# A new order of work in the token mixer, with the values added in the PSUM banks, and the top-k list made on 128 partitions

## The edit

In the mixer the value projection is no longer made with q, k and gate into a bank of its own. `w_v` is negated once in the setup, and four matmuls a step add `-v` for chunk `r` into the `KST` columns of `rec_banks` ahead of the read of the state, so that the bank then holds `stored - v`; `beta_pair` carries the other sign. With it the copy `v4` on ScalarE and the subtraction `rhs_f` on VectorE are gone, and the transposed input is kept for 8 chunks. The lists of the engines are put in another order: on TensorE the z product comes ahead of q, k and gate, the sum of squares ahead of delta, the output's sum of squares between the two halves of delta, and the transposes of `h2` ahead of the add; on VectorE the norm of q and k comes ahead of `d_diag`, whose halves have a decay step between them; on ScalarE the norm of the next chunk and the `h2T` copy stand ahead of the state's copies, and the gate's last two steps behind `inv_norm`; on GpSimd `og` goes ahead of `h`. `dec` and `gam` wait for `alpha0` and `start0` and no more for `beta_copied`.

In the experts the scores lie as 128 partitions of 512: the first half of each pair's tokens on partitions 0 to 63, the second on 64 to 127. The rounds run over both halves at once. The first half's list is transposed as it stands, the second half's reversed (`back`), and an elementwise comparison of the two gives the union's best 128; the rest of the list is merged once more for the late list. One round that stood ahead of the first list's copy now stands elsewhere, two rounds instead of three follow it, later jobs take three or two in turn, and the late list is made one job earlier.

```diff
@@ -383,6 +383,12 @@
                             pool.tensor_tensor(out=o_r[:, 1, :].rearrange("p (u i) -> p u i", i=C), in0=os[:],
                                                in1=g8, op=ALU.mult) \
                                 .then_inc(M["og1_done"], 1)
+                        if act_on(o):
+                            wait(pool, "rms_done", o)
+                            wait(pool, "og1_done", o)
+                            wait(pool, "y_done", o - 2)
+                            pool.tensor_tensor(out=og[:, ko % 2].rearrange("p g t -> p (g t)"), in0=o_r[:, 1, :],
+                                               in1=o_r[:, 0, :], op=ALU.mult).then_inc(M["og_done"], 1)
                         if act_on(n):
                             wait(pool, "xn_done", n)
...
@@ -467,7 +467,7 @@
                             act.activation(o_sq[:].rearrange("p (u c) -> p u c", c=C), os[:], ACT.Square,
                                            bias=zero[:]).then_inc(M["osq_done"], 1)
                         if act_on(c):
-                            wait(act, "proj_done", c)
+                            wait(act, "qk_done", c)
                             wait(act, "inv_done", c - 1)
                             act.activation(sqk[:].rearrange("p m t -> p (m t)"), qkbank[:, :], ACT.Square,
                                            bias=zero[:]).then_inc(M["sq_done"], 1)
@@ -476,36 +476,10 @@
                             act.activation(u32[:], w32[:], ACT.Exp, bias=zero[:]).then_inc(M["expz_done"], 1)
                         if act_on(c):
 
+                            wait(act, "proj_done", c)
                             wait(act, "gate_done", c - 1)
                             act.activation(sig[:, 0, :], vgbank[:, E:2 * E], ACT.Exp, scale=-1.0, bias=zero[:]) \
                                 .then_inc(M["gate_e"], 1)
-                            wait(act, "gate_e", c)
-                            act.activation(sig[:, 1, :], sig[:, 0, :], ACT.Ln, bias=one[:]).then_inc(M["gate_l"], 1)
-                            wait(act, "gate_l", c)
-                            act.activation(sig[:, 2, :], sig[:, 1, :], ACT.Exp, scale=-1.0, bias=zero[:]) \
-                                .then_inc(M["gate_s"], 1)
-                        if act_on(c):
-                            wait(act, "rhsf_done", c - 4, 2)
-                            act.activation(v4[:, kc_].rearrange("p u t -> p (u t)"), vgbank[:, 0:E], ACT.Copy) \
-                                .then_inc(M["vcopy_done"], 1)
-                        if act_on(n):
-
-                            wait(act, "mean_done", n)
-                            wait(act, "xn_done", n - 1)
-                            act.activation(rstd[:, 1:2], mv[:, 1:2], ACT.Ln, bias=eps_ln[:]).then_inc(M["ln_rstd"], 1)
-                            wait(act, "ln_rstd", n)
-                            act.activation(rstd[:, 0:1], rstd[:, 1:2], ACT.Exp, scale=-0.5, bias=zero[:]) \
-                                .then_inc(M["rstd_done"], 1)
-                            wait(act, "rstd_done", n)
-
-                            act.activation(rstd[:, 2:3], mv[:, 0:1], ACT.Copy, scale=rstd[:, 0:1]) \
-                                .then_inc(M["shift"], 1)
-                            wait(act, "shift", n)
-                            act.activation(rstd[:, 3:4], rstd[:, 2:3], ACT.Copy, scale=-1.0).then_inc(M["neg_shift"], 1)
-                            wait(act, "neg_shift", n)
-                            wait(act, "h_done", n - 1)
-                            act.activation(xn[:], x4[:, k, :], ACT.Identity, scale=rstd[:, 0:1], bias=rstd[:, 3:4]) \
-                                .then_inc(M["xn_done"], 1)
                         if act_on(c):
 
                             wait(act, "ss_done", c)
...
@@ -515,6 +489,12 @@
                             wait(act, "q_done", c - 1)
                             act.activation(inv_norm[:], sqk[:], ACT.Exp, scale=-0.5, bias=zero[:]) \
                                 .then_inc(M["inv_done"], 1)
+                        if act_on(c):
+                            wait(act, "gate_e", c)
+                            act.activation(sig[:, 1, :], sig[:, 0, :], ACT.Ln, bias=one[:]).then_inc(M["gate_l"], 1)
+                            wait(act, "gate_l", c)
+                            act.activation(sig[:, 2, :], sig[:, 1, :], ACT.Exp, scale=-1.0, bias=zero[:]) \
+                                .then_inc(M["gate_s"], 1)
                         if act_on(c):
                             wait(act, "k_done", c)
                             wait(act, "kturn_done", c - 2)
@@ -532,6 +512,29 @@
                             wait(act, "lnms_done", o)
                             act.activation(o_r[:, 0, :], o_sq[:], ACT.Exp, scale=-0.5, bias=zero[:]) \
                                 .then_inc(M["rms_done"], 1)
+                        if act_on(n):
+
+                            wait(act, "mean_done", n)
+                            wait(act, "xn_done", n - 1)
+                            act.activation(rstd[:, 1:2], mv[:, 1:2], ACT.Ln, bias=eps_ln[:]).then_inc(M["ln_rstd"], 1)
+                            wait(act, "ln_rstd", n)
+                            act.activation(rstd[:, 0:1], rstd[:, 1:2], ACT.Exp, scale=-0.5, bias=zero[:]) \
+                                .then_inc(M["rstd_done"], 1)
+                            wait(act, "rstd_done", n)
+
+                            act.activation(rstd[:, 2:3], mv[:, 0:1], ACT.Copy, scale=rstd[:, 0:1]) \
+                                .then_inc(M["shift"], 1)
+                            wait(act, "shift", n)
+                            act.activation(rstd[:, 3:4], rstd[:, 2:3], ACT.Copy, scale=-1.0).then_inc(M["neg_shift"], 1)
+                            wait(act, "neg_shift", n)
+                            wait(act, "h_done", n - 1)
+                            act.activation(xn[:], x4[:, k, :], ACT.Identity, scale=rstd[:, 0:1], bias=rstd[:, 3:4]) \
+                                .then_inc(M["xn_done"], 1)
...
@@ -583,7 +581,7 @@
                             act.activation(beta_neg[:, kc_ % 2], ab[:, 1], ACT.Copy, scale=-1.0) \
                                 .then_inc(M["bneg_done"], 1)
                             wait(act, "rpair_done", c - 4, 2)
-                            pair(beta_pair4[:, kc_], ab[:, 1]).then_inc(M["beta_copied"], 1)
+                            pair(beta_pair4[:, kc_], ab[:, 1], neg_side).then_inc(M["beta_copied"], 1)
...
                         link(v.tensor_scalar(xr2[:, 1, :], xr2[:, 1, :], 0.25, None, ALU.max))
                         link(v.scalar_tensor_tensor(out=mod[:, m, :], in0=xr2[:, 0, :], scalar=-1.0,
                                                     in1=xr2[:, 1, :], op0=ALU.add, op1=ALU.mult))
...
@@ -743,29 +743,33 @@
                                 if solving and row + part // 2 < end:
                                     solve_row(even, row + part // 2, part % 2 == 1)
 
-                        def rows_and_decays(place, part0, j0, j1):
+                        def rows_and_decays(place, part0, j0, j1, rest=True):
 
                             for j in range(j0, j1):
                                 if act_on(c):
                                     decay_step(base, j)
                                 rows(place, part0 + j - j0, part0 + j - j0 + 1)
-                            rows(place, part0 + j1 - j0, 2 * C)
+                            if rest:
+                                rows(place, part0 + j1 - j0, 2 * C)
+
+                        def spread_delta(h_):
+
+                            if act_on(r):
+                                wait(v, "delta_mm", *half(r, h_))
+                                wait(v, "add_mm", *half(r - 1, h_))
+                                v.tensor_tensor(out=d_diag[:, units(h_)], in0=bcast(d_units[h_][:, 0:HU].unsqueeze(2), [P, HU, HP, C]),
+                                                in1=bcast(head_mask[:].unsqueeze(1).unsqueeze(3), [P, HU, HP, C]),
+                                                op=ALU.mult).then_inc(M["ddiag_done"], 1)
 
                         base = c * DECAY if act_on(c) else None
                         if act_on(r):
 
                             for h_ in range(2):
                                 wait(v, "read_mm", *half(r, h_))
-                                wait(v, "vcopy_done", r)
                                 wait(v, "beta_copied", r)
-                                wait(v, "rpair_done", *half(r - 1, h_))
-                                v.tensor_tensor(out=rhs_f[:, units(h_)], in0=v4[:, kr, units(h_)], in1=banked(h_, KST),
-                                                op=ALU.subtract).then_inc(M["rhsf_done"], 1)
-                            for h_ in range(2):
-                                wait(v, "rhsf_done", *half(r, h_))
                                 wait(v, "rturn_done", *half(r - 1, h_))
                                 v.tensor_tensor(out=r_pair[:, units(h_)],
```

(214 more changed lines are left out.)

100 lines of the change are left out of this document (58 added, 42 removed).

## The computation

```python
h = _layernorm(x) * (1 + ca) + sa
x = x + ga * attn(h)              # the token mixer
h = _layernorm(x) * (1 + cb) + sb
x = x + gb * ffn(h)               # routed experts

def attn(x):                      # 16 heads of 16
    q = l2norm(x @ Wq) / 4;  k = l2norm(x @ Wk);  v = x @ Wv
    alpha = exp(-exp(A_log) * softplus(x @ Walpha + dt_bias));  beta = sigmoid(x @ Wbeta)
    for t in range(1024):         # a state of 16x16 for each batch and head
        state = alpha[t] * state
        delta = beta[t] * (v[t] - state @ k[t])
        state = state + outer(delta, k[t])
        o[t] = state @ q[t]
    return (rms_norm(o) * rms_w * silu(x @ Wgate)) @ Wout

def ffn(x):                       # 8 experts, hidden 1024
    scores = softmax(x @ router_w.T)
    gate, idx = top_k(scores by (batch, expert) over the 1024 tokens, 257)
    y = gelu(x[idx] @ w1 + b1) @ w2 + b2
    return zeros.at[idx].add(y * gate)
```

## The kernel as it stood

| what | before |
|---|---|
| time, median of 3 | 2631.51 us (2631.2 to 2638.75) |
| the profiled execution | 2636.3 us |
| its span | 2634.6 us |
| TensorE matmul busy | 2305.8 us (88%) |
| VectorE busy | 1913.9 us (73%) |
| ScalarE busy | 1325.2 us (50%) |
| GpSimd busy | 984.5 us (37%) |

### One profiled run, no edit

How to read it: one execution, slowest core, us unless ns; L and a number is a source line. 1 busy time by engine, 2 the same in 40 slices (tenths; PEclk the granted TensorE clock), 3 DMA queues, 4 the chain that set the end, 5 groups by cost and what they waited for, 6 DMA issues and landing times. The chain is left out here.

```text
span 2634.6 us, 53367 instructions
## 1 busy us (share of the span) xinstructions
PE 2305.8 (88%) x18493; PEld 2181.9 (83%) x18493; DVE 1913.9 (73%) x5034; ACT 1325.2 (50%) x3500; POOL 984.5 (37%) x1072
## 2 busy tenths in 40 slices
PE   3589999999999999999999998733899999999998
PEld 2488888888888888888888888723899999999997
DVE  2478888888888888888888888669945555555543
ACT  2336555556555555555555555232444544544543
POOL 2223333333333334333343343232354444444443
PEclk7789999999999999899999999866999999999999
DMA  1022122122122112212212212121223323323222
GB/s 55 13 39 43 41 48 42 41 48 43 41 42 47 42 40 49 44 37 50 41 39 51 40 40 47 30 92 52 33 49 73 78 45 75 78 42 77 46 41 29
DMA packets 346618, 125.59 MB, mean 48 GB/s; under 512 B 280928, under 2 KB 339760, under 8 KB 346224
## 3 DMA queue, kind: packets, MB, share of 16 engines
q1 hardware_dynamic: 321264, 88.48, 15.0%
q0 software_dynamic: 25088, 33.70, 7.9%
HBM read 54.69 MB, written 33.88 MB: 34 GB/s over the span
## 5 line engine op out<-in xcount | busy, mean ns | idle before, releaser
L1629 POOL DMA_INDIRECT out_dram<-ys,row_col x128 | 213.2, 1666 | 395.3 <-DVE ys L1356 375.4
L1069 PE MATMUL gram<-mk,k_diag 128*128 128x96 f32 (+2 forms) x2048 | 269.3, 296 | 49.2 <-DMA k_diag<-k_pair 49.2
L1069 PEld LDWEIGHTS gram<-mk,k_diag 128*128 128x128 f32 x2048 | 262.2, 211 | 56.5 <-DMA k_diag<-k_pair 56.5
L1020 PEld LDWEIGHTS rec_banks<-ap,d_diag 128*128 128x128 f32 x2048 | 233.8, 192 | 75.1 <-issue 74.7
L1497 PE MATMUL bank<-w_hi,act_hi 128*128 128x256 f32 x1024 | 288.2, 281 | 0.0
L1499 PE MATMUL bank<-w_hi,act_lo 128*128 128x256 f32 x1024 | 288.1, 281 | 0.0
L1498 PE MATMUL bank<-w_lo,act_hi 128*128 128x256 f32 x1024 | 288.0, 281 | 0.0
L1020 PE MATMUL rec_banks<-ap,d_diag 128*128 128x96 f32 x2048 | 241.7, 276 | 52.3 <-DVE d_diag L816 52.3
L1328 DVE TENSOR_TENSOR act_lo<-act_full,act_hi 128x512 fp32r<-128x512 f32 x256 | 173.4, 689 | 111.6 <-ACT act_hi L1452 110.8
L960 PE MATMUL rec_banks<-mk,s_diag 128*128 128x96 f32 x2048 | 238.9, 275 | 1.6 <-DVE s_diag L243 1.6
L960 PEld LDWEIGHTS rec_banks<-mk,s_diag 128*128 128x128 f32 x2048 | 235.1, 193 | 1.7 <-issue 1.7
(11 more groups left out here) (257 smaller groups left out, 6703.6 us busy)
## 6 DMA issues: line engine op xcount, KB each, us to landing
k_diag<-k_pair SPq DMA_DIRECT2D x256, 64.0 KB, 2.3
t_diag<-t_pair SPq DMA_DIRECT2D x128, 128.0 KB, 3.6
w_raw<-in_L_ffn_w_dram SPq DMA_DIRECT2D x16, 1024.0 KB
x<-in_L_attn_x_dram SPq DMA_DIRECT2D x64, 128.0 KB
xr<-in_L_attn_x_dram SPq DMA_DIRECT2D x64, 128.0 KB
out_dram<-x SPq DMA_DIRECT2D x64, 128.0 KB
h_rows<-h SPq DMA_DIRECT2D x64, 128.0 KB
tok<-h_rows,row_col POOLq DMA_INDIRECT x128, 2.8
```

The lines of the kernel that those rows point to most:

```text
L1020: ins = pe.matmul(twice(h_, j), d_diag[:, u].rearrange("p g i -> p (g i)"), repeated(moving), start=False, stop=True, skip_group_check=True)
L1069: ins = pe.matmul(window(gram, u, U), k_diag2[:, kc_ % 2, u].rearrange("p g i -> p (g i)"), window(keys, u, U), start=True, stop=True)
L1629: pool.indirect_dma_start(out_rows, bass.IndirectOffsetOnAxis(ap=row_col[:, t, pair:pair + 1], axis=0), ys[:, q % RING, i, :], None, compu ...
```

## Expected

It took TensorE to set the mixer's pace. From 2631.5 us it took off 126 us (90 mixer, 26 between the blocks, 9.5 late list), giving 2505 us, between 2460 and 2575 us.

## On the chip

The edit saved 4.7% of the run time.

| what | before | changed |
|---|---|---|
| time, median | 2631.36 us (2630.73 to 2638.75, 4 runs) | 2510.24 us (2507.32 to 2512.66, 4 runs) |
| ratio to before, 95% interval | | 0.9533 (0.9513 to 0.9554) |
| span of the profiled execution | 2634.6 us | 2510.9 us |
| start of the experts' first transpose on TensorE | 1747.72 us | 1656.60 us |
| start of the first product of expert job 1 | 1823.72 us | 1704.29 us |

The changed kernel is 121 us faster. By the two starts and the two spans in the traces, the mixer gave 91.1 us, the stretch from its end to the first expert product 28.3 us (76.0 to 47.7 us), and the expert jobs 4.3 us (810.9 to 806.6 us).

What follows compares the result with a forecast made beforehand.

Steps and rivals of the forecast that it cites:

- the mixer: The mixer's 64 steps: TensorE's waits come to about 109 us, of which five sixths, 90 us, were estimated to go.
- the way to the first expert product: Between the blocks: 48 passes 0.53 us shorter each, 25 us; with one round gone and reversing and merging added, 26 us less.
- the late list: In the experts: TensorE's 9.5 us wait for this list should go, as it now comes from cheaper rounds.
- the largest term: In the mixer: the new order of the lists takes away waits of TensorE, 90 us of about 109 us.
- three places only: TensorE's mixer waits over 1,000 us: `d_diag` 35.3 us, `k_diag` transfer 17.9 us, bank of the `h` transposes 15.2 us.
- The first list: Top-k between the blocks, 16 rounds of three passes: 512 columns for 1,024 save 25 us, 26 us with the other changes.
- The strongest counter case: State's round in the mixer: TensorE waits 2.7 us a step for `s_diag`, was 1.7; about 2660 us; slower by over 0.3%: 0.05.

## Review

### Why the prediction was right, and where its account was wrong

It gave 2505 us (2460 to 2575) and the kernel took 2510.24 us. The parts were 90 us for the mixer, 26 us for the way to the first expert product and 9.5 us for the late list. The sum held. But the step that gave the largest term, waits taken away by a new order, named the wrong cause, and that its 90 us met the measured 91 to 94 us is in good part luck.

**The mixer: the size right, the account of it wrong.** The prediction said that TensorE stood still at three places only, 68.4 us in 1,000, that the new order of the lists would take these waits away, worth 109 us over 64 steps, and that five sixths of that, 90 us, would stay. The changed mixer beside the experts of before gave 94 us. Three things in the account differ from the runs.

- There were four waits, not three: one of 12.5 us in 1,000 in front of the output product was left out.
- The waits did not fall by five sixths. They were 80.9 us in 1,000 before and 59.4 us after, 2.0 and 1.4 us a step, which is some 40 us over 64 steps. The wait for `d_diag`, which was counted as going, grew from 35.3 us in 40 steps to 53.8 us in 42; the three others went. The other half of the gain lies in the time in which TensorE is counted as busy, 23.0 and 22.3 us a step. About 0.24 us a step of it are products that ran at a low clock before, as told below; what the rest consists of is not shown.
- The order is only about 35 us. With the values in the banks alone, every list in its old order, the kernel took 2579.18 us, 56 us less by ratio. The prediction named the two `rhs_f` as leaving the state's round, but gave this part no time of its own. It is also this part that took the waits: in the old order they were 54.5 us in 1,000 with it alone and 48.7 us with it and the earlier `dec`. The new order on top brought them back up to 59.4 us and still made the kernel faster, a step from 24.1 to 23.7 us.

**The main cause of the measured gain** is the mixer, 91 of the 124 us between the two traces, and in it the values added in the banks: 56 of the 123 us by ratio, the largest part that one run shows. It makes VectorE's work between the end of one `beta_pair` and `d_diag` shorter, worth about 40 us, and ScalarE's ahead of `k_pair`, worth 15 to 19 us. With a copy of the same size left on ScalarE the kernel with the values in the banks kept 41 of the 56 us; and in the kernel before, moving the copy `v` behind `k_pair`, with all work kept, gave 19 us. The 40 us include whatever the new place of the value products on TensorE gives, which no run tried by itself. They are more than the two `rhs_f`, which take 0.41 us from the start of the first to the start of `r_pair`, 26 us over 64 steps. VectorE's timeline in the kernel before:

```profile
1195.89 0.49 DVE L762 TENSOR_TENSOR rhs_f<-v,rec_banks 128x128 f32<-128x128 f32 x2
1196.30 0.75 DVE L767 TENSOR_TENSOR r_pair<-rhs_f,beta_pair 128x256 f32<-128x256 f32 x2
1196.97 0.77 DVE L774 STREAM_TRANSPOSE r_turn<-r_pair 128x256 f32<-128x256 f32 x2
1197.66 0.98 DVE L780 TENSOR_TENSOR rhs<-r_turn 128x128 f32<-128x128 f32 x2
```

GpSimd in the same time:

```profile
1197.56 0.73 POOL L363 TENSOR_TENSOR h<-xn,mod 128x256 f32<-128x256 f32 x1 [1.67 <-ACT xn L607]
1198.37 0.86 POOL L366 TENSOR_TENSOR h<-h,mod 128x256 f32<-128x256 f32 x1
```

And VectorE, then GpSimd, with the values in the banks alone:

```profile
1203.40 0.75 DVE L758 TENSOR_TENSOR r_pair<-rec_banks,beta_pair 128x256 f32<-128x256 f32 x2
1204.06 0.76 DVE L765 STREAM_TRANSPOSE r_turn<-r_pair 128x256 f32<-128x256 f32 x2
1204.75 0.51 DVE L771 TENSOR_TENSOR rhs<-r_turn 128x128 f32<-128x128 f32 x2
```

```profile
1205.11 0.74 POOL L362 TENSOR_TENSOR h<-xn,mod 128x256 f32<-128x256 f32 x1 [1.67 <-ACT xn L602]
```

Before, the two `rhs` lie under GpSimd's two `h` and take 0.98 us together. The first `rhs` began 0.10 us behind the first `h` and took 777 ns. The second began just ahead of the second `h` and took 276 ns; that `h` took 0.86 us. With `rhs_f` gone the two `rhs` end at 1205.26 us, almost before `h` begins at 1205.11 us, and take 0.51 us; over 500 to 1,500 us the mean of one fell from 511 to 264 ns. From the start of `dec` to the end of `rhs` VectorE took 5.41 us before and 4.44 and 4.58 us in two steps with the values in the banks. The Trainium skill, GPSIMD Engine Reference, Specifications, says that GpSimd shares its SBUF interfaces with VectorE, with contention where a VectorE instruction has two SBUF inputs, as `rhs` has. The timeline agrees with it: the `rhs` that came second to a running `h` took 777 ns, the one that came first 276 ns. What this overlap costs the kernel is not shown. No run moved GpSimd's `h` alone, and with the earlier `dec` added to the values the overlap was back, a mean of 512 ns, while the kernel took 2578.61 us against 2579.18 us.

**The order: 35 us, and fragile.** The norm of q and k stands ahead of `d_diag`. With `d_diag` put back ahead of it the changed kernel took 2630.41 us, as long as before the change. The wait for `d_diag` fell from 53.8 to 5.9 us, but `k_pair` waited 93.0 us for `mk`, and behind it ScalarE's norm, GpSimd's `h` and TensorE's transposes came late, 53.2 us of waits there. So the wait for `d_diag` that grew is the cheap place for TensorE to wait. The sum of the waits rose by only 0.4 us a step, of 2.1 us that a step became longer. More than half of the loss is the clock: the granted clock was 0.94 over 500 to 1,500 us instead of 1.00, as the next part shows. The Trainium skill, Perfetto Trace Analysis, Optimization Strategies (under Optimizing DMA Performance), says for an idle TensorE to "optimize those engines that are blocking the critical path". No run here made VectorE faster; this one removed 48 us of one wait by a change of order, and the kernel became 120 us slower, 118 us by ratio.

**TensorE's clock.** The prediction had no term for it. In the kernel before, in 7 of the 53 steps between 180 and 1,500 us the 32 gram products (`gram` from `mk` and `k_diag`) took over 4.2 us instead of 3.75, together 13.0 us more; in the changed kernel in none of 56; with `d_diag` put back in 28 of 51, together 62.8 us more, over half of the 120 us that this kernel is slower. One such place before:

```profile
1109.73 6.96 PE L1069 MATMUL gram<-mk,k_diag 128*128 128x96 f32 x32 [0.73 <-DMA k_diag<-k_pair]
```

and its stretch, with a granted clock of 0.50:

```profile
1111.00:1116.00 5.00, 5.00 (x26) 5.00 (x25) 3.69 (x11) 0.00 (x0) 2.08 (x3) 0.50 0.24 76
```

TensorE had waited for `og`, the bank, and the transfer in the 4 us ahead of it, 0.35, 0.36 and 0.73 us. The Trainium skill, TensorE: Matmul & The Clock Gate, Part 1, says that a monitor of the array's activity sets the clock to half or full. The trace agrees, with the half level in the stretch above and 0.57, a mixture of the two, behind the waits with `d_diag` put back. So short waits just ahead of the gram products went with a loss larger than their own length. That is part of why `dec` moved ahead alone gave only 17 us: TensorE's waits for `d_diag` fell by 16.9 us in 1,000, but 10 of 54 steps had slow gram products, together 19.7 us, instead of 7 of 53.

**The first list: right.** The prediction took 0.53 us off each of 48 passes. They took 692, 685 and 676 ns for 1216, 1210 and 1201, so 0.525 us less on average and 25.2 us in all. The round that left the path and the merge that came were put at 3.6 and 2.5 us, a fall of 26 us with them. GpSimd's first gather begins 39.9 us behind the experts' first transpose where it began 66.5 us behind it, 26.7 us less. The merge of the two halves' lists, in VectorE's timeline:

```profile
1693.53 0.28 DVE L1281 TENSOR_SCALAR place<-place_int,batch_base 128x128 f32<-128x128 uint32 x1
...
1694.79 0.29 DVE L1305 COPY ahead<-rec_banks 128x128 f32<-128x128 f32 x1 [0.58 <-PE gram L1565]
...
1696.09 0.22 DVE L1314 TENSOR_TENSOR gate_col<-ahead,behind 128x64 f32<-128x64 f32 x1
```

**The late list: too large.** The prediction let the whole 9.5 us go; 2.8 us stayed, and the jobs to the end are only 4.3 us shorter. The cheaper rounds are done in time, but the list still stands behind the finish of a job, and that waits for the job's last product. From the start of this finish to the end of the last instruction that TensorE waits for are 2.6 us:

```profile
1771.54 0.69 DVE L1422 TENSOR_TENSOR y_sum<-bank,b_row 128x512 f32<-128x512 f32 x1 [0.99 <-PE bank L1599]
1772.26 0.88 DVE L1429 SCALAR_TENSOR_TENSOR ys<-y_sum,gate_col,gb_row 128x256 f32<-128x256 f32 x2
1773.06 0.28 DVE L1281 TENSOR_SCALAR place<-place_int,batch_base 128x136 f32<-128x136 uint32 x1
...
1773.91 0.23 DVE L1326 TENSOR_SCALAR left_lists<-expert_hot,place 128x8 f32<-128x8 f32 x1
```

The granted clock behind the wait was 0.79 in 1,772 to 1,780 us, and 0.79 in 1,912 to 1,920 us before.

**The strongest counter case did not come.** It was that the next chunk's norm, now ahead of `s_pair` on ScalarE, makes TensorE wait for `s_diag`. VectorE's wait for `s_pair` rose, from 17.6 us in 40 steps to 29.4 us in 42, but no wait of TensorE for `s_diag` stands in 500 to 1,500 us.

What stays open is how the 35 us of the order divide among its moves, as only the place of `d_diag` was tried by itself, and what the order would give without the values in the banks.

### What to carry to other kernels

In a pipeline whose engines hand work round, a wait of TensorE is worth what ends behind it: of four waits here the largest grew and the kernel still gained, and removing that one by a move that delayed `k_pair` cost 118 us, more than half of it through the clock. Count the waits and the busy time of a step apart, before and after; here the waits gave only about half of the mixer's gain, and the order of the lists raised them and still paid. Price a removed instruction in the ring by the time from the ring's hand-over to its end in the timeline, and not by its own row: taking out two `rhs_f` that hold VectorE for 0.41 us a step went with about 40 us over 64 steps. A part of a change that looks like a side effect deserves its own term in the sum, for the total can be right with the wrong parts.

### What was not expected of the hardware

- Behind a wait of 0.41 us and one of 1.38 us TensorE's granted clock was 0.57 for 8 us, and 32 products took 6.39 us for 3.74 us. In the changed kernel a wait of 1.51 us for `d_diag` had 1.00 behind it in 1,205 to 1,216 us. In the one case TensorE was busy 1.29 us of 3 ahead of the fall, in the other it had worked for 9 us with 8.76 us busy.
- A VectorE addition of two SBUF operands took 777 ns when it began 0.10 us behind a GpSimd instruction, and 276 ns when it began just ahead of one.
- The passes of the top eight on 64 partitions of 1,024 columns took 1216, 1210 and 1201 ns, on 128 partitions of 512 columns 692, 685 and 676 ns: 0.525 us less. Columns and partitions changed together, so what each is worth alone is not shown.
